# Twelve linear layers: value products in 32-row diagonal blocks, projection by diagonal tiles, the next layer's keys among the last states

## The diff under test

The value product M is made in two halves of eight batches instead of four groups. Of each batch only the four 32x32 diagonal blocks are computed, each by a matmul with 32 columns of weights in its own column tile of the array, so that N is 128x32 a batch and not 128x128. The adding of `ob`, the mask, GpSimd's product and the sum z go over these compact blocks. The projection R takes, for each batch, four matmuls of 32x32 weights in the diagonal tiles of the array in place of one of 128x128. The order of the steps changes: the next layer's U and its first M go among this layer's last S, the second M goes behind the first R, the new means behind the second T, and the key and value means behind the last T. VectorE and ScalarE take their work in an order that fits.

```diff
@@ -272,11 +272,14 @@
         U, N, R = sb(own, "l_U", [P, B, C]), sb(own, "l_N", [P, B, C]), sb(own, "l_R", [P, B, C])
         Bm, prod_N = sb(own, "l_B", [P, B, C]), sb(own, "l_prod", [P, B, C])
         w = sb(own, "l_w", [P, 2, WCOLS])
-        hmask = sb(own, "l_hmask", [P, 16])
+        hmask = sb(own, "l_hmask", [P, 4])
         means = sb(own, "l_means", [P, NL + 1, B])
         z = sb(own, "l_z", [P, B])
         kw, spread = sb(own, "l_kw", [P, 2 * B]), sb(own, "l_spread", [P, 8, 2 * B])
         vb, ob = sb(own, "l_vb", [P, B]), sb(own, "l_ob", [P, B, 8])
+        HB = B // 2
+        own_block = lambda t: t[:].rearrange("p b c -> p (b c)")[:, 0:B * 32].rearrange("p (b k) -> p b k", k=32)
+        N32, prod32 = own_block(N), own_block(prod_N)
         invT, eps = sb(own, "g_invT", [P, P]), sb(own, "g_eps", [P, 1])
         st, mv, rs, nm = (sb(own, "g_" + n, shape) for n, shape in (
             ("st", [P, NT, 6]), ("mv", [P, NT, 2]), ("rs", [P, NT]), ("nm", [P, NT])))
@@ -322,10 +325,14 @@
         d_wsc, g_wu, d_wr, g_wq, d_xsc, g_xu, d_xr, g_xq = (sem("q_" + n) for n in ("dwsc", "gwu", "dwr", "gwq", "dxsc", "gxu", "dxr", "gxq"))
         d_c, d_prod, d_x, d_bn, d_ag, d_n = (sem("f_" + n) for n in ("dc", "dprod", "dx", "dbn", "dag", "dn"))
 
-        order = [("U", g) for g in range(NB)] + [("M", g) for g in range(NB)] + [
-            ("R", 0), ("R", 1), ("A", 0), ("R", 2), ("A", 1), ("R", 3), ("A", 2), ("A", 3)]
-        tail = [("T", g) for g in range(NB)] + [("S", q) for q in range(NQ)]
-        uses = [(l,) + s for l in range(NL) for s in order + (tail if l < NL - 1 else [("F", g) for g in range(NB)])]
+        middle_ = [("R", 0), ("M", 1), ("R", 1), ("A", 0), ("R", 2), ("A", 1), ("R", 3), ("A", 2), ("A", 3)]
+        uses = [(0, "U", 0), (0, "U", 1), (0, "U", 2), (0, "M", 0), (0, "U", 3)]
+        for l in range(NL):
+            uses += [(l,) + s for s in middle_]
+            if l < NL - 1:
+                uses += [(l, "T", g) for g in range(NB)] + [(l, "S", q) for q in range(6)]
+                uses += [(l + 1, "U", 0), (l, "S", 6), (l + 1, "U", 1), (l, "S", 7), (l + 1, "M", 0), (l + 1, "U", 2), (l + 1, "U", 3)]
+        uses += [(NL - 1, "F", g) for g in range(NB)]
         BANKS, SMALL = 7, 7
         bank_of = {s: n % BANKS for n, s in enumerate(uses)}
         before = {s: uses[n - BANKS] for n, s in enumerate(uses) if n >= BANKS}
@@ -346,7 +353,7 @@
                 else:
                     eng.wait_ge({"U": e_U, "R": e_R, "T": e_T}[kind], ONE + NB * l + n + 1)
             elif kind == "M":
-                eng.wait_ge(s_add, ONE + NB * l + n + 1)
+                eng.wait_ge(s_add, ONE + 2 * l + n + 1)
             elif kind == "A":
                 eng.wait_ge(e_A, ONE + NB * l + n + 1)
             else:
@@ -443,12 +450,19 @@
                             mm = nc.tensor.matmul(o[:, C * k:C * k + C], state[:, b, 0:C], w[:, p, W_K], start=True, stop=True)
                         mm.then_inc(p_U, 1)
                     elif kind == "M":
-                        pe.wait_ge(e_U, ONE + NB * l + n + 1)
-                        nc.tensor.matmul(o, w[:, p, W_V], U[:, rows(n), :], start=True, stop=True).then_inc(p_M, 1)
+                        pe.wait_ge(e_U, ONE + NB * l + 2 * n + 2)
+                        for k in range(4):
+                            K = slice(32 * k, 32 * k + 32)
+                            mm = nc.tensor.matmul(o[K, 0:32 * HB], w[:, p, W_V][:, K], U[:, HB * n:HB * n + HB, K], start=True, stop=True,
+                                                  tile_position=(0, 32 * k))
+                        mm.then_inc(p_M, 1)
                     elif kind == "R":
-                        pe.wait_ge(e_N, ONE + NB * l + n + 1)
-                        for k, b in enumerate(bs):
-                            mm = nc.tensor.matmul(o[:, C * k:C * k + C], N[:, b], w[:, p, W_P], start=True, stop=True)
+                        pe.wait_ge(e_N, ONE + 2 * l + n // 2 + 1)
+                        for i, b in enumerate(bs):
+                            for k in range(4):
+                                K = slice(32 * k, 32 * k + 32)
+                                mm = nc.tensor.matmul(o[K, C * i:C * i + C], N32[K, b], w[K, p, W_P], start=True, stop=True,
+                                                      tile_position=(32 * k, 32 * k))
                         mm.then_inc(p_R, 1)
                     elif kind == "A":
                         pe.wait_ge(e_R, ONE + NB * l + n + 1)
@@ -478,9 +492,9 @@
                 key_value_means(0)
                 for l, kind, n in uses:
                     layer_step(l, kind, n)
-                    if (kind, n) == ("T", NB - 1) or (kind, n) == ("F", 1):
+                    if (kind, n) == ("T", 1) or (kind, n) == ("F", 1):
                         new_means(l)
-                    if (kind, n) == ("S", 1):
+                    if (kind, n) == ("T", NB - 1):
                         key_value_means(l + 1)
 
                 def hidden0(u):
@@ -611,15 +625,15 @@
                     if s < NCH:
                         aggregate(s)
 
-                def mask_values(l, g):
-                    dve.wait_ge(p_M, ONE + NB * l + g + 1)
-                    if g == 0:
+                def mask_values(l, q):
+                    dve.wait_ge(p_M, ONE + 2 * l + q + 1)
+                    if q == 0:
                         dve.wait_ge(s_ob, ONE + l + 1)
-                    full = N[:, rows(g), :].rearrange("p b (h j) -> p b h j", h=16)
-                    nc.vector.tensor_tensor(full, bank(l, "M", g).rearrange("p (b h j) -> p b h j", b=G, h=16),
-                                            ob[:, rows(g), None, :].broadcast_to([P, G, 16, 8]), ALU.add).then_inc(s_add, 1)
-                    dve.wait_ge(s_add, ONE + NB * l + g + 1)
-                    nc.vector.tensor_tensor(full, full, hmask[:, None, :, None].broadcast_to([P, G, 16, 8]), ALU.mult).then_inc(e_N, 1)
+                    own_heads = N32[:, HB * q:HB * q + HB].rearrange("p b (h j) -> p b h j", h=4)
+                    nc.vector.tensor_tensor(own_heads, bank(l, "M", q)[:, 0:32 * HB].rearrange("p (b h j) -> p b h j", b=HB, h=4),
+                                            ob[:, HB * q:HB * q + HB, None, :].broadcast_to([P, HB, 4, 8]), ALU.add).then_inc(s_add, 1)
+                    dve.wait_ge(s_add, ONE + 2 * l + q + 1)
+                    nc.vector.tensor_tensor(own_heads, own_heads, hmask[:, None, :, None].broadcast_to([P, HB, 4, 8]), ALU.mult).then_inc(e_N, 1)
 
                 def plus_eye(l, g):
                     dve.wait_ge(p_A, ONE + NB * l + g + 1)
@@ -627,8 +641,8 @@
                                             ALU.add).then_inc(e_A, 1)
 
                 def query_sums(l):
-                    dve.wait_ge(s_zp, ONE + NB * l + NB)
-                    nc.vector.tensor_reduce(z[:], prod_N[:], AX.X, ALU.add).then_inc(s_z, 1)
+                    dve.wait_ge(s_zp, ONE + 2 * l + 2)
+                    nc.vector.tensor_reduce(z[:], prod32, AX.X, ALU.add).then_inc(s_z, 1)
 
                 def means_of(l):
                     dve.wait_ge(s_Z, ONE + l + 1)
@@ -680,18 +694,22 @@
 
                 with_bias(0)
                 for l in range(NL):
-                    for g in range(NB):
-                        mask_values(l, g)
-                    for g in range(NB):
-                        plus_eye(l, g)
+                    if l == 0:
+                        mask_values(l, 0)
+                    mask_values(l, 1)
+                    plus_eye(l, 0)
+                    plus_eye(l, 1)
                     query_sums(l)
+                    plus_eye(l, 2)
+                    plus_eye(l, 3)
+                    if l < NL - 1:
+                        means_of(l)
+                        with_bias(l + 1)
                     sign_weights(l)
                     if l < NL - 1:
-                        means_of(l)
-                        new_state(l, 1)
-                        with_bias(l + 1)
-                        for q in (3, 5, 7):
+                        for q in (1, 3, 5, 7):
                             new_state(l, q)
+                        mask_values(l + 1, 0)
                 for g in (1, 3):
                     dve.wait_ge(p_F, ONE + g + 1)
                     nc.vector.tensor_copy(Pm[:, rows(g), :], four(bank(NL - 1, "F", g))).then_inc(e_Fd, 1)
@@ -831,16 +849,20 @@
                     nc.scalar.activation(state[:, 2 * q:2 * q + 2].rearrange("p b (k c) -> p b k c", k=3)[:, :, 0:3:2],
                                          bank(l, "S", q).rearrange("p (b k c) -> p b k c", b=2, k=2), ACT.Copy).then_inc(e_Sa, 1)
 
+                for g in range(NB):
+                    take(0, "U", g)
                 for l in range(NL):
-                    for g in range(NB):
-                        take(l, "U", g)
                     for g in range(NB):
                         take(l, "R", g)
                     if l < NL - 1:
```

(18 more changed lines are left out.)

## The program it belongs to

```python
for i in range(12):                              # x: [16, 256, 128]
    qkv = x @ Wqkv[i].T + bqkv[i]
    q, k, v = jnp.split(qkv, 3, axis=-1)         # 16 heads of 8 channels each
    ...
    att = jnp.einsum('bhqd,bhkd->bhqk', q, k) * scale
    y = jnp.einsum('bhqk,bhkd->bhqd', att, v)
    ...
    x = y @ Wproj[i].T + bproj[i] + x
```

## The kernel as it stood

| what | value |
| --- | --- |
| median of 3 runs | 2120.07 us (2119.04 to 2124.32) |
| profiled execution: its time | 2119.58 us |
| profiled execution: its span | 2117.8 us |
| busy share of the span, TensorE / VectorE / ScalarE / GpSimd | 90% / 70% / 58% / 40% |
| mean granted TensorE clock | 0.958 of full speed |
| granted clock in the linear layers (60 to 380 us) | 1.00 |
| busy in 60 to 380 us, TensorE / VectorE / ScalarE / GpSimd | 310.13 / 190.35 / 118.22 / 83.67 us of 320 |

### One profiled run, no edit

How to read it: one execution, slowest core, us unless ns; L and a number is a source line. 1 busy time by engine, 2 the same in 40 slices (tenths; PEclk the granted TensorE clock), 3 DMA queues, 4 the chain that set the end, 5 groups by cost and what they waited for, 6 DMA issues and landing times. The chain is left out here.

```text
span 2117.8 us, 39395 instructions
## 1 busy us (share of the span) xinstructions
PE 1913.5 (90%) x15688; PEld 1360.7 (64%) x15701; DVE 1489.6 (70%) x2079; ACT 1218.7 (58%) x2386; POOL 843.2 (40%) x494
## 2 busy tenths in 40 slices
PE   6999999998599776889999999998699999959998
PEld 5777776444599554756766666665466666635665
DVE  4566656676799794567877778784499999954455
ACT  4333333766455375556666666674499999953222
POOL 3222223655000363014444444444688888830000
PEclk9999999999799997979999999998699999989999
DMA  2000000000000002000000000000000000015442
GB/s 76 19 19 19 19 19 4 1 1 1 2 1 1 1 1 70 2 14 2 1 2 2 2 1 2 2 2 1 1 2 2 2 2 2 2 36 121 96 92 56
DMA packets 31332, 36.91 MB, mean 17 GB/s; under 512 B 6096, under 2 KB 19568, under 8 KB 31152
## 3 DMA queue, kind: packets, MB, share of 16 engines
q1 hardware_dynamic: 31152, 34.39, 6.6%
HBM read 31.83 MB, written 2.56 MB: 16 GB/s over the span
## 5 line engine op out<-in xcount | busy, mean ns | idle before, releaser
L2174 POOL TENSOR_TENSOR b_lg<-b_lg,b_decay 128x2048 f32<-128x2048 f32 x64 | 290.8, 4544 | 52.5 <-DVE b_lg L2138 52.4
L1860 POOL TENSOR_TENSOR gl_AT<-gl_AT 128x768 f32<-128x768 f32 x64 | 130.1, 2033 | 302.1 <-DVE gl_AT L1805 302.1
L2101 ACT ACTIVATE b_lg<-b_lg,b_nm 128x256 f32<-128x256 f32 x512 | 217.6, 501 | 6.9 <-DVE b_nm L2143 6.9
L2138 DVE TENSOR_SCALAR b_lg<-ps 128x2048 f32<-128x2048 f32 x64 | 146.6, 2291 | 40.6 <-PE ps L2003 39.5
L2020 PE MATMUL ps<-eye,b_lg 128*128 128x128 f32 x1024 | 141.5, 282 | 14.4 <-ACT b_lg L2101 13.7
L2143 DVE TENSOR_REDUCE b_nm<-b_lg 128x8 f32<-128x2048 f32 x64 | 145.6, 2275 | 1.7 <-POOL b_lg L2174 1.5
L2020 PEld LDWEIGHTS ps<-eye,b_lg 128*128 128x128 f32 x1024 | 114.4, 144 | 47.3 <-ACT b_lg L2101 23.5
L163 PE MATMUL ps<-m_diag,m_g 128*128 128x128 f32 x1024 | 128.9, 287 | 17.6 <-DVE m_g L244 15.0
L244 DVE TENSOR_TENSOR_SCAN m_g<-m_du,m_a 128x1028 f32<-128x1028 f32 x64 | 140.9, 2273 | 1.4 <-PE ps L163 0.9
L163 PEld LDWEIGHTS ps<-m_diag,m_g 128*128 128x128 f32 x1024 | 123.9, 201 | 25.2 <-DVE m_g L244 12.7
L2343 ACT ACTIVATE x_a<-ps,x_b 128x512 f32<-128x512 f32 x72 | 49.5, 687 | 139.6 <-PE ps L2295 94.3
(11 more groups left out here) (381 smaller groups left out, 4823.9 us busy)
## 6 DMA issues: line engine op xcount, KB each, us to landing
x_gb<-gate_rows SPq DMA_DIRECT2D x14, 1024.0 KB, 9.9
l_w<-in_wl SPq DMA_DIRECT2D x12, 322.0 KB, 2.8
x_res<-in_x SPq DMA_DIRECT2D x8, 256.0 KB, 5.2
x_gb<-gate_rows SPq DMA_DIRECT2D x16, 128.0 KB, 3.0
out<-x_res SPq DMA_DIRECT2D x8, 256.0 KB, 2.3
x_w<-in_x_w SPq DMA_DIRECT2D x3, 576.0 KB, 5.3
l_spread<-kw_rows SPq DMA_DIRECT2D x12, 128.0 KB, 2.4
gl_bias<-in_g_bg SPq DMA_DIRECT2D x1, 512.0 KB, 4.9
```

The source lines that it names most:

```text
L1860: nc.gpsimd.tensor_tensor(A[:, 0], A[:, 0], A[:, 1], ALU.add).then_inc(s_sum, 1)
L2101: ins = nc.scalar.activation(lg[:, s % LG, k // 2, k % 2], lg[:, s % LG, k // 2, k % 2], ACT.Exp, bias=nm[:, s % LG, k:k + 1])
L2138: nc.vector.tensor_scalar(lg[:, s % LG].rearrange("p g t k -> p (g t k)"), ps[:, 0:4].rearrange("p g k -> p (g k)"), -CLAMP, CLAMP, ALU.ma ...
L2174: nc.gpsimd.tensor_tensor(lg[:, s % LG].rearrange("p g t k -> p g (t k)"), lg[:, s % LG].rearrange("p g t k -> p g (t k)"), decay[:].rearr ...
```

## A guess before measuring

The prediction took TensorE to bound the linear layers. Value product 2.3, projection 0.1 and gaps 0.3 made 2.7 us a layer, about 31 us over 12 layers: 2120 - 30 = 2090 us, 8 times in 10 between 2076 and 2116 us.

## On the chip

The kernel now needs 1.7% less time.

The kernel after took 2085.49 us (median of 4 runs, 2084.12 to 2086.14) beside 2119.56 us for the kernel before in the same comparison: ratio 0.983, 95% interval 0.9815 to 0.9847, so 34 us less. In the two profiled executions the linear layers, from the first key product to the first product of the stage behind them, took 317.9 us before (40.1 to 358.0 us) and 287.1 us after (39.4 to 326.5 us): 30.8 us less. The rest of the difference lies in stages that the change does not touch; from the first product of the last stage to the end, the traces of this study show 208.3 to 213.1 us from kernel to kernel. So lengths of the linear layers are compared here beside the times.

What follows compares the result with a forecast made beforehand.

Steps and rivals of the forecast that it cites:

- TensorE sets the pace: Linear layers: TensorE is busy in 26.25 of a layer's 26.86 us, so other engines can win only 0.6 us.
- The value product saves 2.3 us a layer, by 79 ns for a record in four column tiles: Value product, linear layers: 16 records of 79 ns, about 1.3 us a layer instead of 3.6, saving 2.3 us.
- The projection stays as it is, 4.4 against 4.3 us a layer: Projection, linear layers: 128 small records at 33 ns take 4.3 us a layer, about the same as 4.4 now.
- Of 0.6 us of gaps some 0.3 us close: Linear layers: of 0.6 us of gaps caused by masks, some 0.3 us close as other products cover the copies.
- The sum: Linear layers: 2.3 + 0.1 + 0.3 = 2.7 us a layer, about 31 us over 12 layers, ending at 2090 us.
- The way to the other side: Projection: 32x32 tiles do not overlap or weight loads show, over 60 ns a record; at 79 ns, near 2157 us.

## Review

### Why the prediction was right, and where its terms were not

The forecast was 2090 us, within 2076 to 2116 us, and the kernel after took 2085.49 us. The main cause of the outcome is the value product. In four column tiles, of the diagonal blocks alone, it occupies TensorE for 15.3 us of the 12 layers and not for 43.2 us, and TensorE was already the engine that set the length of a layer. Making the full product again beside the compact one brought 43.7 us back onto the linear layers; taking the old order back cost only 2.2 us there. The steps taken one by one give the ledger, in us of one layer: 26.86 before; 25.55 with the new order of products alone; 26.63 with the projection's tiles as well; 24.32 with the compact value product and masks, and the means in their new place, as well, which is the kernel after.

- *TensorE sets the pace.* Right. A layer of the kernel after has a TensorE record running in 24.32 of 24.32 us, and the full value product, added to it, cost 3.79 us a layer (28.11 against 24.32 us), a little more than the 3.44 us that it took before from start to start (205.48 to 208.92 us).
- *The value product saves 2.3 us a layer, by 79 ns for a record in four column tiles.* Right. 15.3 us for 192 records are 80 ns each, the last step of the ledger is 2.31 us, and from start to start the product fell from 3.44 us to two halves of 0.57 us, by 2.30 us. The Trainium skill, TensorEngine Tiling (Array Packing), section Overview, gives up to 4 times for a dimension of 32 or less. The trace agrees where such records follow one another: in another stage of the kernel before eight of them, of 256 columns, took 0.43 us from start to start, 54 ns each, and 24 full-array records of the same length in the kernel after took 5.26 us, 219 ns each, a factor of four. In the layer itself, where each half of the value product ends in a change of form, it was 0.57/8 = 71 ns, a factor of about three.
- *The projection stays as it is, 4.4 against 4.3 us a layer.* Mis-sized: with its tiles a layer took 1.08 us longer (26.63 against 25.55 us). The tiles themselves came out as estimated. With the compact form in the old order, where two tiled groups stand in a row, the pair took 1.88 us, so 0.88 us for the one ahead of its like if the other takes its usual 1.00 us, and a full-array group takes 0.89 us. What the estimate had no term for is the change of form: a layer goes between full-array and tiled products eight times. A tiled group ahead of another form takes 1.00 us, and a full-array product of two records, as the query product of a group is, 0.86 us among its like, takes 0.95 to 0.97 us with a tiled group on one side of it and 1.06 us between two. The Trainium skill, TensorEngine Tiling (Array Packing), section Tiling Modes, says that a change of tiling mode drains TensorE; the trace agrees that a change costs time, about 0.1 us on the full-array product, and no record shows what TensorE does in it. Bringing a layer's projections together, with four changes fewer, took 0.40 us from the query products.
- *Of 0.6 us of gaps some 0.3 us close.* Mis-sized: the order alone took 1.31 us from a layer. The 0.61 us were time in which no record ran. A record's own modelled end covers part of each wait: in the kernel before, the first two projection groups started 1.33 us apart (208.92 to 210.25 us), where 0.89 us is the distance without a wait, so 0.44 us were lost and 0.28 us were shown as idle. The Trainium skill, Perfetto Trace Analysis, section Tensor Engine Instruction, says that the end of a TensorE record is estimated and not observed; the trace agrees with such an overlap, for 0.16 us of the 0.44.
- *The sum.* 2.3 + 0.1 + 0.3 = 2.7 us a layer was forecast; -1.31 + 1.08 - 2.31 = -2.54 us was measured. The two mis-sized terms, +1.2 us of the projection and -1.0 us of the gaps, nearly cancelled, so 2090 us came close to 2085.5 us, within its range, for a reason that was partly luck.
- *The way to the other side,* records of the projection at over 60 ns, did not happen: 32 of them took 1.00 us, 31 ns each.

How much the smaller masks are worth by themselves depends on the order. In the old order they, the column tiles and the projection's tiles together brought a layer from 26.86 to 24.60 us, and a wait of 0.32 us for the first mask was left. In the new order the layers read here show no wait for a mask, full or small, so there the last step of the ledger is the value product's. A run with the small masks and the full product alone was not made, and what the masks give in the old order stays open.

### What to carry to other kernels

Where an engine is busy in nearly all of a stage, price a change by the distance from one group's start to the next in a stretch without waits, not by busy time or by the idle time shown: modelled ends hide both waits and the cost of a change of form. When small tiles replace a full-array product, count how often the sequence goes from one form to the other, price each change (here about 0.1 us on the full-array product and 0.1 us on the tiled group ahead of the change), and keep products of one form together where no wait comes up for it. A change that costs nothing in a kernel full of waits (the projection's tiles: 2120.37 against 2119.0 us) can cost 1.08 us a layer once the waits are gone, so test a part in the surroundings in which it will stand.

### What the runs showed of the hardware

A full-array product of two 512-column float32 records took 0.86 us between full-array products, 0.95 to 0.97 us with a tiled group on one side and 1.06 us between two tiled groups. A group of 16 tiled products in four diagonal 32x32 tiles (32 records) took 1.00 us ahead of a product of another form and 0.88 us ahead of its like, an estimate from the 1.88 us of two groups in a row; the four full-array products that it replaces took 0.89 us. So these tiles cost as much as the full array, and the loss lay in the changes of form, 1.08 us a layer with eight of them. Four column tiles side by side were worth a factor of four where they followed one another (54 against 219 ns a record of 256 columns), and about three in groups of eight between products of other forms (71 ns). The granted clock stayed at 1.00 in all these layers, so none of this is the clock.
